# A two-pass edge kernel of a graph network: one of two scalar matmuls of the first edge pass becomes an addition on VectorE

### What does this kernel compute?

```python
y0, y1 = (rsh[:, 0], rsh[:, 1:4])
w1 = rbf @ W_rbf
m1_s, m1_v = _cg_tp(msg_s, msg_v, y0, y1, w1[:, :CS], ...)
# scalars of m1_s: [w_ss * s * y0, w_vv0 * (v . y1) / sqrt(3)], 64 + 32 channels
a = (m1_s @ W_alpha).reshape(e, H, AS_)
...
val_s = m1_s @ Ws_val
val_v = jnp.einsum('ecx,cd->edx', m1_v, Wv_val)
val_v = val_v * jax.nn.sigmoid(val_s @ Wg)[..., None]
val_s = jax.nn.sigmoid(val_s)
```

### What was edited?

VectorE adds rows 0 to 31 of `prod[4]` to those of `prod[0]`, right after the product that makes `prod[4]`. The scalars are then one matmul instead of two; the first matmul of the vectors (`wV4`) is moved ahead of it, and waits as before for all five products. The weight tile `wX4`, with its two loads and its scaling in the stage before, goes.

```diff
-        wX0, wX4 = part(128), part(128)
+        wX0 = part(128)
...
-                    ld(wX4[0:32, col:col + 64], m[64:96, :])
...
-                mul(wX4[0:32, :], S3)
...
+        l_made, prod_made, dots_added = event("l_made", 5), event("prod_made", 5), event("dots_added")
...
                         product(j, 4)
+
+                        wait(dve, prod_made, j)
+                        nc.vector.tensor_tensor(prod[0][0:32, :], prod[0][0:32, :], prod[4][0:32, :], ALU.add).then_inc(dots_added.sem, 1)
...
                         wait(pe, prod_made, j)
-                        mm(ps[:, 2, :], wX0, prod[0], start=True, stop=False)
-                        mm(ps[:, 2, :], wX4, prod[4], start=False, stop=True).then_inc(x_made.sem, 1)
                         mm(ps[0:96, 5, :], wV4, prod[4], start=True, stop=True)
+                        wait(pe, dots_added, j)
+                        mm(ps[:, 2, :], wX0, prod[0], start=True, stop=True).then_inc(x_made.sem, 1)
```

More of the change, by code:

```diff
@@ L909, in build @@
         f_turned, f_kept = event("f_turned", 2), event("f_kept", 2)
-        l_made, prod_made = event("l_made", 5), event("prod_made", 5)
+        l_made, prod_made, dots_added = event("l_made", 5), event("prod_made", 5), event("dots_added")
         x_made, v_made, xv_kept = event("x_made"), event("v_made"), event("xv_kept", 3)
```

### Where does the old version spend its time?

How to read it: one execution, slowest core, us unless ns; L and a number is a source line. 1 busy time by engine, 2 the same in 40 slices (tenths; PEclk the granted TensorE clock), 3 DMA queues, 4 the chain that set the end, 5 groups by cost and what they waited for, 6 DMA issues and landing times. The chain is left out here.

```text
span 4332.9 us, 83235 instructions
## 1 busy us (share of the span) xinstructions
PE 3647.0 (84%) x18610; PEld 2207.1 (51%) x18610; DVE 2946.5 (68%) x7742; ACT 2105.3 (49%) x7975; POOL 2388.2 (55%) x1918
## 2 busy tenths in 40 slices
PE   4888877999999999999999999675777787488888
PEld 3566653445445445445445445244555555355555
DVE  7666654666666666666666666246888898599998
ACT  4444433555455455455555445134666666433333
POOL 2777765444344344344444343065888888676666
PEclk9999999999999899899999999568999999799999
DMA  2222222122222222222222221028999999500000
GB/s 54 57 56 55 57 57 48 46 57 56 51 55 53 50 55 53 49 56 53 51 57 56 50 51 47 30 67 188 203 195 195 201 196 194 113 31 16 22 4 8
DMA packets 410298, 324.09 MB, mean 75 GB/s; under 512 B 184671, under 2 KB 334638, under 8 KB 409887
## 3 DMA queue, kind: packets, MB, share of 16 engines
q1 hardware_dynamic: 289260, 204.54, 17.0%
q0 software_dynamic: 120752, 116.79, 15.6%
HBM read 215.36 MB, written 105.72 MB: 74 GB/s over the span
## 5 line engine op out<-in xcount | busy, mean ns | idle before, releaser
L1036 POOL DMA_INDIRECT room<-src_rows,room x416 | 405.6, 975 | 995.8 <-DMA room<-in_order 727.1
L1245 ACT ACTIVATE room<-ps 128x164 f32<-128x164 f32 (+7 forms) x1105 | 430.5, 409 | 891.3 <-PE ps L1455 423.9
L1803 POOL DMA_INDIRECT aggs<-room x416 | 659.5, 1585 | 161.6 <-issue 74.7
L1090 DVE TENSOR_TENSOR room<-ps,room 128x512 f32<-128x512 f32 x520 | 329.0, 682 | 355.9 <-PE ps L1362 355.5
L1036 POOL DMA_INDIRECT room<-dst_rows,room x416 | 463.1, 1113 | 140.5 <-issue 140.5
L562 POOL DMA_INDIRECT in_order<-room x416 | 409.4, 984 | 233.6 <-issue 127.4
L1079 DVE SCALAR_TENSOR_TENSOR room<-ps,room 128x128 f32<-128x128 f32 (+1 forms) x1664 | 455.4, 335 | 116.8 <-PE ps L1379 91.2
L1379 PE MATMUL ps<-room 96*128 96x480 f32 x832 | 388.9, 590 | 1.4 <-DVE room L1079 1.4
L1295 ACT ACTIVATE room<-ps,room 128x32 f32<-128x32 f32 (+1 forms) x1664 | 328.8, 314 | 91.6 <-PE ps L1370 91.6
L2211 ACT ACTIVATE room<-ps 128x500 f32<-128x500 f32 (+1 forms) x350 | 169.7, 499 | 348.3 <-PE ps L2273 287.4
L1916 PE MATMUL ps<-room 128*128 128x352 f32 x832 | 327.6, 477 | 0.0
(11 more groups left out here) (298 smaller groups left out, 7675.4 us busy)
## 6 DMA issues: line engine op xcount, KB each, us to landing
room<-proj_rows SPq DMA_DIRECT2D x416, 272.0 KB
sums<-room SPq DMA_DIRECT2D x416, 82.0 KB
room<-in_order SPq DMA_DIRECT2D x208, 52.0 KB, 2.0
aggs<-room SPq DMA_DIRECT2D x108, 78.1 KB
room<-aggs SPq DMA_DIRECT2D x20, 390.6 KB
proj_rows<-room SPq DMA_DIRECT2D x27, 265.6 KB
in_order<-room POOLq DMA_INDIRECT x416, 2.1
room<-src_rows,room POOLq DMA_INDIRECT x416
```

Source lines behind the costliest of these rows:

```text
L1036: nc.gpsimd.indirect_dma_start(to[b][:, t * D:(t + 1) * D], None, table, bass.IndirectOffsetOnAxis(ap=e_pay[q][:, t, c:c + 1].bitcast(I32) ...
L1090: nc.vector.tensor_tensor(by_tile(prod[k]), ps[:, at:at + 2, 256 * half:256 * half + 256].rearrange("p b (i e) -> p b i e", i=2), by_tile( ...
L1245: nc.scalar.activation(out_, in_, ACT.Copy, scale=scale).then_inc(ev.sem, 1)
L1803: nc.gpsimd.indirect_dma_start(aggs[t], bass.IndirectOffsetOnAxis(ap=m_first[k.off % 4][:, t:t + 1], axis=0), m_msg[b][:, t, :], None, com ...
```

### How fast was the old version?

| | |
|---|---|
| time before, median of 3 | 4317.84 us (4306.55 to 4328.92) |
| the profiled execution's own time, its span | 4334.74 us, 4332.9 us |
| TensorE (PE) busy | 3647.0 us, 84% of the span |
| VectorE (DVE) busy | 2946.5 us, 68% |
| GpSimd (POOL) busy | 2388.2 us, 55% |
| ScalarE (ACT) busy | 2105.3 us, 49% |
| one step of the edge pass without a batch's end (two passes of L1379 in the timeline) | from 1402.57 to 1420.50 us |

### Did it help?

The edit cost 1.1% of the run time.

The changed kernel takes 4366.47 us (median of 4, 4349.92 to 4376.01) against 4319.26 us for the kernel before measured beside it: a ratio of 1.0107, 95% interval 1.0064 to 1.015. It is slower by about 47 us.

What follows compares the result with a forecast made beforehand. The prediction took a ring of TensorE, ScalarE and VectorE to bound each edge-pass step. 91 ordinary steps times 0.21 us saved 19 us, less a few for batches, giving 4301 us, range 4268 to 4340.

Steps and rivals of the forecast that it cites:

- The addition on VectorE is free: Edge pass, VectorE: the sum costs some 0.65 us, is done near 1408.9, wanted near 1410.04, so nobody waits for it.
- The way up to the scalars does not shorten: Edge pass step, TensorE: two matmuls still end with the scalars, now the vectors' and the scalars'; no time saved there.
- 0.21 us of ScalarE's wait for the gates' matmul can be saved in an ordinary step: Behind the scalars: gate matmul 0.95 us earlier, but ScalarE's copies, relu and tanh leave only 0.21 us to save.
- The sum: Edge pass total: 91 ordinary steps times 0.21 us give 19 us, less a few for batches.
- The ends of batches give nothing: At a batch's end other work of ScalarE and VectorE releases TensorE, so no saving was counted.
- The rest of the removed matmul becomes idle time of TensorE: Edge pass: the rest of the removed 100 us becomes TensorE idle time before L1474 and L1396.
- The clock stays up: Edge pass, TensorE: longer pauses were taken not to lower the granted clock; no loss was counted in 4301 us.
- the other outcome: Edge pass: pauses lower the clock, half the ordinary steps lose 3 us, about 4440 us; any slowdown over 0.5% got 0.16.
- the sorting stage from 200 to 700 us: Evidence against a clock fall: this stage is idle a fifth of the time at a clock of 1.00.
- the ring: Edge pass step: TensorE to the scalars, ScalarE's copies and tanhs, VectorE's gating and weighing, TensorE again; TensorE waits 0.73 us.

### Why was the prediction wrong?

The forecast was 4301 us, a small gain; the time is 4366.47 us, against 4319.26 us for the kernel before. The main cause of the outcome is TensorE's granted clock. The edge pass has 104 steps, 71 of them ordinary ones (`sum_rows`, the matmuls that wait for VectorE's weighing, already has work, and no batch closes). With one matmul less in a step and a step hardly shorter, TensorE stands still for 1.08 us instead of 0.56 before the first matmul of `sum_rows`. At that pause its clock falls to half, for 6.8 us each time, in 30 of the 71 ordinary steps (3 before). A fallen step takes 20.66 us, an unfallen one 17.70. The 27 steps that fell anew cost 73.8 us in the profiled executions; all else in the pass gave back 20 us.

Point by point:

- *The addition on VectorE is free.* Right. It took 0.68 us and was done 1.16 us before the scalars' matmul started; with the addition left out the kernel took 4368.71 us, no less.
- *The way up to the scalars does not shorten, and 0.21 us of ScalarE's wait for the gates' matmul can be saved in an ordinary step.* Right, and in size: at full clock an ordinary step went from 17.91 to 17.70 us. The sum took 91 such steps and some 19 us; there are 71, and the 41 that stayed at full clock gave 8.3 us.
- *The ends of batches give nothing.* Nearly: 25.42 to 25.17 us in the mean, 6 us in all.
- *The rest of the removed matmul becomes idle time of TensorE.* Right: the pause doubled. The error was to price that idle time at nothing.
- *The clock stays up.* This step failed. The forecast named the fall as the other outcome (pauses that act as one at a batch's end does, 3 us each, half of the ordinary steps, 4440 us) and set it aside because the sorting stage from 200 to 700 us is idle a fifth of its time at a clock of 1.00. That 1.00 is no measurement: the trace has no record of the clock before 689 us, and four transposes that take 0.66 us at a clock of 1.00 and 1.11 us at 0.50 took 1.11 us in that stage. By its durations the stage ran at the half clock, so the row gave no ground for setting the other outcome aside, and rather spoke for it. The price of one fall was right (2.96 us); their share was 30 in 71.

The runs show that it is the clock and not the added work. With a matmul that nobody reads put into the pause, and the addition kept, the pause was 0.32 us, no ordinary step fell, and the kernel took 4252.7 us: 114 us less than the changed kernel and 1.7% less than the one before. With the single scalars' matmul put ahead of the vectors' one, the scalars came earlier, the step shortened with TensorE's work to 17.06 us, the pause was back at 0.56 us, no ordinary step fell, and the kernel took 4246.74 us, 83 us less than the kernel before beside it (4329.39 us). So the removed matmul was worth about 80 us (69 us of the pass in the profiled executions), some 9 of them from the three falls of the kernel before that are gone too, and it was the reordering that turned it into a loss: it kept the scalars where they were and left the saving as a pause.

What stays open is which steps fall, and how often. In the changed kernel the pause is 1.05 to 1.08 us in the 30 steps that fell and in the 41 that did not, so its length does not tell them apart. They are not scattered either: 26 of the 30 are among the first three of the six ordinary steps behind a batch's end. No run tests why. With one idle VectorE operation put into the kernel before, ahead of the pause, the pause was 1.17 us, and 14 of 71 ordinary steps fell, not 30. Each count is of one execution, and these two executions lie at opposite ends of their runs (the slowest of the changed kernel, the fastest of the other), so part of the difference may be the execution. The changed kernel also has one matmul less in each step and a second small gap, of 0.09 us, between the gates' matmul (L1471 before) and that of the attention inputs (L1474); with it TensorE stands still for 1.16 us in an ordinary step of either kernel, so the sum of its idle time does not explain the two counts. What does was not tried.

### What carries over to other kernels?

When TensorE is close to the limit, but a ring of other engines ends the step, work taken off TensorE turns into a pause, and a pause can cost more than the work did: look at the granted clock in windows of a microsecond around TensorE's longest pause before pricing idle time at nothing. Put the saved time where the ring is shortened by it, here by issuing first what the other engines wait for. Before a clock figure of another stage is used as evidence, compare the duration of one identical instruction there and where both levels are on record; here that would have turned the forecast's argument around.

### What did the runs show of the hardware?

A matmul whose result nobody reads, 0.92 us in each step, made the changed kernel 114 us faster. 36 us of the pass's gain lay at the batch ends, which have half-clock time in the kernel before as well (229 us of them).
